# Joint attention tails on two row tiles, query copies on ScalarE, and an experts stage that holds three units

### What does this kernel compute?

```python
# joint attention: 64 images of 145 tokens, 8 query heads, one key/value head of 64
scores = jnp.einsum('bhsd,bdt->bhst', q, k) * scale
attn = jax.nn.softmax(scores, axis=-1)
ctx = jnp.einsum('bhst,btd->bhsd', attn, v)
...
# experts: NE = 8, TOPK = 2, HID = 170
for e in range(NE):
    hh = jax.nn.silu(flat @ w1[e].T) * (flat @ w3[e].T)
    out = out + weights[:, e:e + 1] * (hh @ w2[e].T)
```

### Which lines change?

Joint stage: the tails of a unit lie in two halves of a tile, at rows 0 and 64, one half for each of its row tiles; the half of 34 rows is multiplied by its own image's values (130 columns), each into a bank of its own. The transposed tail tile has 98 rows where it had 68. The tile that joined two images' tails is gone. Both halves of the queries land in the two score banks of one parity, and one ScalarE activation copies them; VectorE copies none. Experts stage: TensorE issues the up products one unit further ahead, with the same three pairs of banks. In a tail unit VectorE multiplies the linear half (a bank) by the silu first and by the gates second, and the first product frees the banks.

```diff
-        self.v_tail = [sb(f"jo_v_tail{s}", [self.BU * self.KT, self.BU * D1]) for s in range(self.NBP)]
-        self.v_cross = [sb(f"jo_v_cross{k}", [self.BU * self.KT, self.BU * D1]) for k in range(self.NBP // 2)]
+        self.v_tail = [sb(f"jo_v_tail{s}", [C + 2 * self.KT, 2 * D1]) for s in range(self.NBP)]
         self.landed = whole.enter_context(nc.semaphore("jo_weights_landed"))
 
...
-        for blocks in self.v_tail + self.v_cross:
-            sp.dma_start(blocks[:], self.dram["tail_blocks"]).then_inc(self.landed, 16)
+        for blocks in self.v_tail:
+            for k in range(2):
+                rows, wide = 2 * self.KT, blocks.shape[1]
+                sp.dma_start(blocks[C * k:C * k + rows], self.dram["tail_blocks"][0:rows, 0:wide]).then_inc(self.landed, 16)
...
-    pr_tail = [sb(f"jo_pr_tail{u}", [TM, BU * KT]) for u in range(2)]
+    pr_tail = [sb(f"jo_pr_tail{u}", [TM, 2, C]) for u in range(2)]
     pT = [sb(f"jo_pt{u}", [KM, BU, TM]) for u in range(2)]
-    pT_tail = [sb(f"jo_pt_tail{u}", [BU * KT, TM]) for u in range(2)]
+    pT_tail = [sb(f"jo_pt_tail{u}", [TR, TM]) for u in range(2)]
...
-    TURNED, TAIL, CTX, QUERIES = 4, 5, 6, 7
+    TURNED, TAIL, CTX = 4, 5, 6
     xl = [Landed(nc, m.whole, f"jo_x_landed{s}", 2) for s in range(NBP)]
-    vl = [Landed(nc, m.whole, f"jo_v_landed{s}", 3 + BU) for s in range(NBP)]
...
+            for k in range(2):
+                for r in range(2):
+                    at = C * k + KT * r
+                    sp.dma_start(v_tail[s][at:at + KT, D1 * r:D1 * r + KD], rows[KM:T]).then_inc(vl[s].sem, 16)
...
-            to = ((QUERIES, 0), (odd_bank(asked_at[s, k]), 2 * T))
             for par in range(2):
                 rows = slice(C * par, C * par + C)
-                mm = pe.matmul(ps[:, to[par][0], to[par][1]:to[par][1] + T], wqk[rows, k], xs[s][rows], start=True, stop=True)
+                mm = pe.matmul(ps[:, banks_of(asked_at[s, k]) + par, 2 * T:3 * T], wqk[rows, k], xs[s][rows], start=True, stop=True)
...
-                pe.wait_ge(dve_q.sem, dve_q.at(f"q{first.index(n)}1", i))
...
-                pe.wait_ge(dve_q.sem, dve_q.at(f"q{bs}{bk}", at + more))
+                pe.wait_ge(act_q.sem, act_q.at(f"q{bs}{bk}", at + more))
...
-            pe.transpose(ps[0:BU * KT, TAIL, 0:TM], pr_tail[u][:, 0:BU * KT], m.ident[0:TM, 0:TM]).then_inc(pe_t.mark(f"t{n}"), 1)
+            pe.transpose(ps[0:TR, TAIL, 0:TM], pr_tail[u][:].rearrange("p k t -> p (k t)")[:, 0:TR], m.ident[0:TM, 0:TM]).then_inc(pe_t.mark(f"t{n}"), 1)
...
-            pe.matmul(ps[0:TM, CTX, 0:BU * D1], pT_tail[u][:], (v_tail[s0] if s0 == s1 else v_cross[s0 // 2])[:], start=True, stop=False)
+            for k, s in enumerate(images):
+                rows = slice(C * k, C * k + 2 * KT)
+                pe.matmul(ps[0:TM, CTX + k, 0:2 * D1], pT_tail[u][rows], v_tail[s][rows], start=True, stop=False)
             pe.wait_ge(act_t.sem, act_t.at(f"t{n}", i))
             pe.sem_inc(m.gate, 1)
             for b in range(BU):
-                mm = pe.matmul(ps[0:TM, CTX, b * D1:(b + 1) * D1], pT[u][:, b, :], v[(s0, s1)[b // 2]][:], start=False, stop=b == BU - 1)
+                k, r = divmod(b, 2)
...
-            act.activation(q[s][:, :, 2 * k], ps[:, QUERIES, 0:T], ACT.Copy).then_inc(act_q.mark(f"q{s}{k}"), 1)
+            at = banks_of(asked_at[s, k])
+            act.activation(q[s][:, :, 2 * k:2 * k + 2].rearrange("c t r -> c r t"), ps[:, at:at + 2, 2 * T:3 * T], ACT.Copy).then_inc(act_q.mark(f"q{s}{k}"), 1)
...
-            act.activation(pr_tail[u][:, 0:BU * KT].rearrange("p (b t) -> p b t", b=BU), sc[u][:, :, KM:T], ACT.Exp).then_inc(act_e.mark(f"e{n}"), 1)
+            act.activation(pr_tail[u][:, :, 0:2 * KT].rearrange("p k (r t) -> p k r t", r=2),
+                           sc[u][:, :, KM:T].rearrange("p (k r) t -> p k r t", k=2), ACT.Exp).then_inc(act_e.mark(f"e{n}"), 1)
...
-            act.activation(pT_tail[u][0:BU * KT], ps[0:BU * KT, TAIL, 0:TM], ACT.Copy).then_inc(act_t.mark(f"tail{n}"), 1)
+            act.activation(pT_tail[u][:], ps[0:TR, TAIL, 0:TM], ACT.Copy).then_inc(act_t.mark(f"tail{n}"), 1)
...
             S.start(dve)
+        for u in range(2):
+            dve.memset(pr_tail[u][:], 0.0)
...
-        def copy_queries(s, i, k):
-            dve.wait_ge(pe_q.sem, pe_q.at(f"q{s}{k}", i))
-            if k == 0:
-                dve.wait_ge(pe_sc.sem, pe_sc.before(f"s{last_unit[s]}", i))
-            dve.tensor_copy(q[s][:, :, 2 * k + 1], ps[:, odd_bank(asked_at[s, k]), 2 * T:3 * T]).then_inc(dve_q.mark(f"q{s}{k}"), 1)
-
...
-            o = ps[0:TM, CTX, 0:BU * D1].rearrange("p (b d) -> p b d", b=BU)
+            o = ps[0:TM, CTX:CTX + 2, 0:2 * D1].rearrange("p k (r d) -> p k r d", r=2)
             dve.wait_ge(pe_v.sem, pe_v.at(f"v{n}", i))
-            dve.reciprocal(rs[u][:], o[:, :, KD]).then_inc(dve_v.mark(f"recip{n}"), 1)
+            dve.reciprocal(rs[u][:].rearrange("p (k r) -> p k r", k=2), o[:, :, :, KD]).then_inc(dve_v.mark(f"recip{n}"), 1)
...
             (s0, j0), (s1, j1) = tiles(n)
-            parts = [(s0, j0, 0, BU)] if s0 == s1 else [(s0, j0, 0, 2), (s1, j1, 2, BU)]
+            parts = [(s0, j0, 0, 2)] if s0 == s1 else [(s0, j0, 0, 1), (s1, j1, 1, 2)]
             for s, j, a, b in parts:
-                done = dve.tensor_tensor(ctx[s][:, 2 * j:2 * j + b - a, :], o[:, a:b, 0:KD], cols(rs[u][:, a:b].unsqueeze(2), KD), ALU.mult)
+                done = dve.tensor_tensor(ctx[s][:, 2 * j:2 * j + 2 * (b - a), :].rearrange("p (k r) d -> p k r d", r=2), o[:, a:b, :, 0:KD],
+                                         cols(rs[u][:, 2 * a:2 * b].rearrange("p (k r) -> p k r", r=2).unsqueeze(3), KD), ALU.mult)
...
+    def banks_read(eng, n, i):
+
+        S, k = (dve_h, "h") if block((n - 3) % NU)[2] is None else (dve_g, "g")
+        eng.wait_ge(S.sem, back(S, k, n, i, 3))
+
...
-            sp.wait_ge(dve_g.sem, dve_g.before(f"g{s * NBK + UNITS.index('t2')}", i))
+            sp.wait_ge(dve_h.sem, dve_h.before(f"h{s * NBK + UNITS.index('t2')}", i))
...
-            pe.wait_ge(dve_h.sem, back(dve_h, "h", n, i, 3))
+            banks_read(pe, n, i)
...
                 for n in range(first + 1, first + NBK, 2):
-                    up(n + 1, i)
-                    if not (end and n + 2 >= units):
-                        up(n + 2, i)
+                    for k in (n + 2, n + 3):
+                        if not (end and k >= units):
+                            up(k, i)
                     down(n, i)
                     down(n + 1, i)
                 if not (end and first + NBK >= units):
-                    up(first + NBK + 1, i)
+                    up(first + NBK + 2, i)
                 turn(s, i)
...
-        for n in range(2):
+        for n in range(3):
             up(n, 0)
...
-            act.wait_ge(dve_h.sem, back(dve_h, "h", n, i, 3))
+            banks_read(act, n, i)
             act.activation(silu[n % 3][0:k], ps[0:k, 2 * (n % 3), 0:N], ACT.Silu).then_inc(act_s.mark(f"s{n}"), 1)
...
             for n in range(units):
-                if n % NBK and not (end and n + 1 >= units):
-                    silu_of(n + 1, i)
+                if n % NBK and not (end and n + 2 >= units):
+                    silu_of(n + 2, i)
...
-                    if not (end and n + 2 >= units):
-                        silu_of(n + 2, i)
+                    if not (end and n + 3 >= units):
...
         def hidden(n, i):
             s, e, t = block(n)
             b, k = n % 3, rows_of(n)
-            gate = silu[b][0:k]
+            linear = ps[0:k, 2 * b + 1, 0:N]
+            dve.wait_ge(act_s.sem, act_s.at(f"s{n}", i))
+            if t is None:
+                dve.wait_ge(pe_d.sem, back(pe_d, "d", n, i, 3))
+                dve.tensor_tensor(hid[b][0:k], linear, silu[b][0:k], ALU.mult).then_inc(dve_h.mark(f"h{n}"), 1)
+                return
+            dve.tensor_tensor(gated[b][0:k], linear, silu[b][0:k], ALU.mult).then_inc(dve_g.mark(f"g{n}"), 1)
+            dve.wait_ge(dve_g.sem, dve_g.at(f"g{n}", i))
             if t == 0:
                 dve.wait_ge(tl[s].sem, tl[s].at(i))
-            dve.wait_ge(act_s.sem, act_s.at(f"s{n}", i))
-            if t is not None:
-                dve.tensor_tensor(gated[b][0:k], silu[b][0:k], gate_tail[s][0:k, t].rearrange("k j p -> k (j p)"), ALU.mult).then_inc(dve_g.mark(f"g{n}"), 1)
-                dve.wait_ge(dve_g.sem, dve_g.at(f"g{n}", i))
-                gate = gated[b][0:k]
             dve.wait_ge(pe_d.sem, back(pe_d, "d", n, i, 3))
-            dve.tensor_tensor(hid[b][0:k], ps[0:k, 2 * b + 1, 0:N], gate, ALU.mult).then_inc(dve_h.mark(f"h{n}"), 1)
+            dve.tensor_tensor(hid[b][0:k], gated[b][0:k], gate_tail[s][0:k, t].rearrange("k j p -> k (j p)"), ALU.mult).then_inc(dve_h.mark(f"h{n}"), 1)
```

More of the change, by code:

```diff
@@ L247 @@
     H, KD, BU, KT, NBP = 8, 64, 4, T - 128, 4
-    LOADS = 9 + 6
+    LOADS = 9 + 8
     def __init__(self, nc, stack, whole, dram):
@@ L1743, in joint_phase @@
     D1 = KD + 1
```

(35 more changed lines are left out.)

### What does the profiler show before the change?

One profiled execution on the slowest core, in us unless ns is written; L12 is line 12 of the kernel. 1 busy time (PEld: TensorE's weight loads), 2 busy tenths in 40 slices (PEclk: granted clock), 3 DMA queues, 4 the chain that ended last, 5 costly groups with the idle time before them and its releaser, 6 DMA issues.

```text
span 1825.7 us, 42316 instructions
## 1 busy us (share of the span) xinstructions
PE 1623.7 (89%) x13175; PEld 1122.8 (61%) x13200; DVE 1213.7 (66%) x2655; ACT 821.9 (45%) x1931; POOL 347.6 (19%) x236
## 2 busy tenths in 40 slices
PE   7988888689688999999999798799997679999998
PEld 4666666555436888888888654688886523333333
DVE  6955556655653777777777556599996645666654
ACT  3334444238153555555555345255555423333333
POOL 1030000000100000000000000255443075664651
PEclk9967788689887999999999899699996589999999
DMA  9912000000434222222222366100001186455450
GB/s 179 157 39 93 1 2 1 5 2 1 98 91 83 68 65 57 58 63 59 61 61 57 96 222 189 30 21 23 23 16 27 33 162 125 103 112 118 94 127 8
DMA packets 189990, 129.14 MB, mean 71 GB/s; under 512 B 90560, under 2 KB 175800, under 8 KB 188408
## 3 DMA queue, kind: packets, MB, share of 16 engines
q1 hardware_dynamic: 189912, 128.11, 31.4%
HBM read 94.23 MB, written 33.56 MB: 70 GB/s over the span
## 4 chain that ended last, share of the span: by engine, by line
PE 65%; DVE 19%; issue 6%; ACT 4%; SPq 3%; DMA 3%; DVEq 0%; ACTq 0%; POOL 0%; POOLq 0%
PE banks L3100 9%; PE banks L1932 6%; PE banks L1904 6%; PE banks L3113 6%; PE banks L1928 5%; PE banks L1916 3%; PE banks L2137 3%; PE banks L744 3%; PE banks L383 2%; DVE ca_sc L2643 2%; DVE ca_rows L2654 2%; PE banks L1885 2%; DVE ca_mx L2638 1%; PE banks L2774 1%; DVE xsum L563 1%
## 5 line engine op out<-in xcount | busy, mean ns | idle before, releaser
L3172 ACT ACTIVATE ex_silu<-banks 128x464 f32<-128x464 f32 (+2 forms) x220 | 122.5, 557 | 206.7 <-PE banks L3101 204.2
L3236 POOL TENSOR_TENSOR ex_gz<-ex_z,ex_gate_rows 64x928 f32<-64x928 f32 x80 | 182.5, 2311 | 135.3 <-DMA ex_gate_rows<-gates_d 108.2
L3213 DVE TENSOR_TENSOR ex_hid<-banks,ex_silu 128x464 f32<-128x464 f32 x160 | 102.2, 641 | 150.9 <-ACT ex_silu L3172 146.1
L2021 DVE TENSOR_REDUCE jo_max<-banks 116x4 f32<-116x580 f32 x160 | 121.9, 762 | 83.7 <-PE banks L1904 83.7
L2704 POOL TENSOR_TENSOR ca_k<-ca_t 128x290 f32<-128x290 f32 x32 | 25.7, 804 | 784.2 <-DVE ca_t L2630 784.2
L3100 PE MATMUL banks<-ex_z,ex_wup 64*128 64x464 f32 x320 | 157.8, 593 | 12.5 <-issue 12.5
L1932 PEld LDWEIGHTS banks<-jo_v,jo_pt 128*116 128x116 f32 x1280 | 157.0, 183 | 13.0 <-issue 0.3
L3101 PE MATMUL banks<-ex_gz,ex_wup 64*128 64x464 f32 x320 | 157.8, 593 | 0.0
L1932 PE MATMUL banks<-jo_v,jo_pt 128*116 128x65 f32 x1280 | 150.8, 261 | 0.0
L1987 ACT ACTIVATE jo_pt_tail<-banks 68x116 f32<-68x116 f32 x160 | 42.1, 263 | 202.8 <-PE banks L1917 202.8
L1904 PE MATMUL banks<-jo_x,jo_q 64*116 64x145 f32 x1280 | 123.3, 310 | 8.3 <-issue 4.3
(11 more groups left out here) (458 smaller groups left out, 3615.8 us busy)
## 6 DMA issues: line engine op xcount, KB each, us to landing
po_cx<-ctx_d SPq DMA_DIRECT2D x64, 290.0 KB, 3.9
ex_gate_rows<-gates_d SPq DMA_DIRECT2D x20, 928.0 KB, 7.2
ctx_d<-jo_ctx SPq DMA_DIRECT2D x64, 280.0 KB
img<-in_x SPq DMA_DIRECT2D x96, 128.0 KB, 6.5
ex_gate_tail<-gates_d SPq DMA_DIRECT2D x160, 76.1 KB
jo_x<-xt_d SPq DMA_DIRECT2D x128, 36.2 KB, 2.1
ca_z<-zt_d SPq DMA_DIRECT2D x64, 72.5 KB, 2.3
ex_z<-zt_d SPq DMA_DIRECT2D x40, 116.0 KB, 2.6
```

Of the source, the lines that this page charges most:

```text
L2021: dve.tensor_reduce(mx[u][:].rearrange("p (j r) -> p j r", r=2), scored, X, ALU.max).then_inc(dve_sc.mark(f"max{n}"), 1)
L3172: act.activation(silu[n % 3][0:k], ps[0:k, 2 * (n % 3), 0:N], ACT.Silu).then_inc(act_s.mark(f"s{n}"), 1)
L3236: pool.tensor_tensor(gz[s][low, 2 * k:2 * k + 2].rearrange("c e (j p) -> c e j p", j=JG), z[s][low].rearrange("c (j p) -> c j p", j=JG).un ...
```

### What were the times without the change?

| what | before |
|---|---|
| time, median of 3 (lowest to highest) | 1837.79 us (1835.28 to 1845.3) |
| time of the profiled execution, its span | 1827.49 us, 1825.7 us |
| TensorE, VectorE, ScalarE, GpSimd busy | 89%, 66%, 45%, 19% of the span |
| joint stage, 576.5 to 1036 us: TensorE, VectorE, ScalarE busy | 449.8, 353.8, 258.0 of 459.5 us, granted clock 0.99 |
| experts stage, 1486 to 1826 us: TensorE, VectorE, ScalarE, GpSimd busy | 317.2, 198.7, 130.8, 181.2 of 340 us, granted clock 1.00 |
| joint weight loads of TensorE: tail transpose (116x68), transposes (116x128) | 114 ns, 153 ns mean |
| joint query copies: ScalarE (L1971), VectorE (L2031) | 419 ns x124, 412 ns x124 in the stage |
| first product of a tail unit on VectorE (L3209), 126x464 | 1051 ns mean; a second product (L3213) of that size 641 ns |

### Faster or slower?

New time over old: 0.9565, so faster.

The kernel after takes 1752.43 us (median of 4 runs, 1749.65 to 1756.03), the kernel before 1836.78 us (median of 4, 1835.28 to 1845.3): ratio 0.9565, 95% interval 0.9524 to 0.9607.

A forecast was written before the change was run, and what follows sets the result against it. The prediction took TensorE as the almost unbroken chain of the joint stage, and waits of down products in the experts stage. 1837.8 - 26 (joint) - 14 (experts) = about 1798 us, 8 in 10 between 1780 and 1818 us.

The forecast's parts named there:

- The tails on row tiles, 26 us: Joint attention stage: splitting the tail product gains 0.2 us per unit, wider tile returns 0.04; net 26 us over 160 units.
- the rival in which they don't: Joint stage: 34-row products don't overlap, doubled query copy adds a wait; 32 us lost, 1861 us in all; slower 0.03.
- The copies VectorE loses are off the chain: Joint stage: VectorE has room, so taking its query copies away was given no gain of its own.
- The pairs of down products, 9 us: Experts stage: longer look-ahead ends the second product's wait, 1.25 to 1.16 us a pair, 9 us over 100 pairs.
- Gates second, with the remaining idle time, 5 us: Experts stage: banks go before the product colliding with GpSimd; with longer look-ahead most remaining idle time, some 5 us, goes.

### Why was the prediction wrong in size?

The direction was right (faster), and the time of 1798 us was 46 us too high, outside the range. The main cause of the gain is that two waits of TensorE went that the forecast had priced at nothing (the first) or at a third (the second): the scores no longer wait for VectorE's query copy, and the second down product of a pair no longer waits for its tile. The joint changes (tails and query copies) alone brought the kernel to 0.9717 of its time (1782.7 for 1833.3 us), the longer look-ahead alone to 0.9861 (1803.5 for 1835.4 us); the two multiply to 0.958, and the full change measured 0.9565.

**The tails on row tiles, 26 us: right for TensorE's own work.** The forecast took 0.2 us a unit from the tail product and gave back 0.04 us for the wider tile. In the steps from the start of the queries to that of the transposes the change took 0.21 us (0.362 + 0.536 + 0.776 us before, 0.254 + 0.327 + 0.880 us after) in the 124 units with queries and 0.12 us in the 33 without, some 30 us in all. With the tails alone changed the 33 units lost 0.22 us each; where the other 0.1 us went in the full change wasn't isolated. The two products of 34 rows do overlap: the rival in which they don't, and the kernel gets slower, did not occur, and TensorE nowhere waited for ScalarE's doubled query copy in the joint stage. What was given back came from another place than forecast. The wider tile cost nothing visible: in units without queries the step from the last transpose to the scores is 0.197 us before and after. The value product behind the tails is longer by 0.10 us, since its first weight load is no longer hidden (871.53 us for both the load and the matmul after; 904.11 and 904.33 us before), while that of the tail product, which was not hidden before (903.79 and 903.80 us), now is (871.09 and 871.21 us). The Trainium skill, "TensorEngine Tiling (Array Packing)", Key Properties, says that changing the tiling mode drains TensorE; the rows agree in that the exposed load moved to the new place where row tiles are followed by the whole array. That this term of 26 us came to anything near its size in the kernel is owed to the query copies, whose move the forecast had priced at nothing; alone the tails brought 4 us in the trace.

**"The copies VectorE loses are off the chain": this step failed.** The forecast said that VectorE had room, and named no row for it (it was busy 354 of 460 us), and priced the move of its query copies at nothing. But scores, maximum (0.76 us), subtraction (0.76 us), the copy of the odd queries (0.41 us) and the next scores formed a loop of 2.93 us (0.2 us of it between the end of the copy and the scores), and TensorE's own work was 2.83 us. With the tails alone changed the median unit with queries stayed at 2.93 us and TensorE waited 23.2 us for the copy; with the copies alone moved it fell to 2.83 us (kernel at 0.9911); with both to 2.61 us. With the tails changed and that copy cut from 0.41 to 0.19 us, and nothing else, it fell to 2.72 us. So the joint stage lost 40.8 us in the trace, not 26, and with the copies left on VectorE it lost 4. The Trainium skill, "TensorEngine Tiling (Array Packing)", PSUM Bottleneck, warns of this: tiling speeds up TensorE but not the reading of PSUM, which may become the limit, and here the trace of the tails alone shows it.

**The pairs of down products, 9 us: the term was mis-sized.** The forecast saw that the second of two down products waits for its hidden tile and rightly said that the longer look-ahead would end this, but its price came from the wrong row: a pair of 1.16 us was taken for one without a wait. In that pair the second product's tile had been finished at 1713.88 us (1713.25 + 0.63) and its weights loaded at 1713.99 us, so it had waited too. A pair that doesn't wait takes 0.94 us. These are the rows of before, in the timeline:

```profile
1713.25 0.63 DVE L3213 TENSOR_TENSOR ex_hid<-banks,ex_silu 128x464 f32<-128x464 f32 x1
...
1713.44 0.23 PEld L3113 LDWEIGHTS banks<-ex_hid,ex_wdn_tail 126*64 126x64 f32 x4 [0.96 <-issue]
...
1713.99 0.23 PEld L3113 LDWEIGHTS banks<-ex_hid,ex_wdn 128*64 128x64 f32 x4 [0.32 <-issue]
1714.02 0.61 PE L3113 MATMUL banks<-ex_hid,ex_wdn 128*64 128x232 f32 x4
```

and of after, in the same view, where the second product's weights load under the first (at 1646.36 for matmuls from 1646.56):

```profile
1646.11 0.61 PE L3111 MATMUL banks<-ex_hid,ex_wdn_tail 126*64 126x232 f32 x4
...
1646.36 0.34 PEld L3111 LDWEIGHTS banks<-ex_hid,ex_wdn 128*64 128x64 f32 x4
1646.56 0.56 PE L3111 MATMUL banks<-ex_hid,ex_wdn 128*64 128x232 f32 x4
```

Over 99 pairs the mean fell from 1.255 to 0.966 us, 29 us, which is the whole of the 28.4 us that the experts stage lost.

**Gates second, with the remaining idle time, 5 us: failed.** The forecast expected a gain from giving a tail unit's banks back before its second multiplication. With this part alone the kernel measured 1.0022 of its time (0.9995 to 1.0049). With the look-ahead alone the experts stage was 316.3 us long, as with both. The banks do come free earlier, which takes 3.2 us from the up products, but the tail unit's tile comes later, and 19 of 98 pairs wait for it, 3.0 us in all. The product that reads no bank did not get cheaper but dearer (1.375 us mean for 1.102 us). Of the 60 times it ran, 37 overlapped one of GpSimd's gate products in time before, with a mean of 1.39 us, and 45 after, with 1.62 us; the others took 0.64 us in both kernels. The Trainium skill, "SBUF — State Buffer", Summary, says that of a VectorE operation with two SBUF inputs and a GpSimd operation that reads SBUF the second waits for the first; these means agree, and the order of the two multiplications only moves which of them has both inputs in SBUF.

**The starting point.** The traces show 71.8 us, the medians 84.4 us. The rest is the spread of single executions: the profiled one of before was 9.3 us below its median and that of after 3.6 us above. The range of 38 us had no room for a second limit in the joint stage, and a good part of the 40 us forecast lay on the tails, which alone brought 17 us of their 26 (ratio 0.9918, 0.987 to 0.9965) and 4 us in the trace.

### What carries over to other kernels?

Before a term is taken off one engine, add up every closed loop through the other engines that passes through the same instruction, and compare it with that engine's own work on a unit: here 2.93 against 2.83 us, at a busy share of 77% on VectorE. Where the two are close, shortening the longer brings only the distance between them, shortening the shorter brings next to nothing, and both together bring more than the sum of the two. When a wait is priced from a row "without the wait", make sure in the timeline that every tile which that row needs was ready well before it.

### What did the runs show of the hardware?

Semaphore instructions on TensorE that find their condition met cost nothing visible here: after the change the scores' weights load 0.160 to 0.162 us behind the last transpose's in 153 of 158 units, with none to three such instructions between. Where the first has to wait, those behind it show as well: in the kernel before, with a copy that ended 0.02 to 0.04 us late, the gap was 0.17 to 0.18 us with one instruction (29 units) but 0.25 to 0.39 us with two (43 units). A doubled ScalarE copy from two banks was far from doubled, 0.70 us for 290 columns against 0.42 us for 145. A pair of down products of eight instructions takes 0.94 us where both tiles are ready and 1.26 us in most pairs where the second is not (82 of 99 in the kernel before).
